# The order of the 25 node tiles in each layer of a graph network, turned round

### What does this kernel compute?

```python
for l in range(L):
    ht = jnp.einsum('nd,rdo->nro', h, W_rel[l])
    msg = ht[src, etype]
    h_rel = jax.ops.segment_sum(msg, dst, num_segments=n)
    h_rel = h_rel + h @ W_loop[l] + b_rel[l]
    z = (h @ W_gat[l]).reshape(n, H, DH)
    el = jnp.sum(z * attn_l[l], axis=-1)
    er = jnp.sum(z * attn_r[l], axis=-1)
    e = jax.nn.leaky_relu(el[src] + er[dst], 0.2)
    m = jax.ops.segment_max(e, dst, num_segments=n)
    ex = jnp.exp(e - m[dst])
    denom = jax.ops.segment_sum(ex, dst, num_segments=n)
    alpha = ex / denom[dst]
    h_gat = jax.ops.segment_sum(alpha[:, :, None] * z[src], dst, num_segments=n)
    h_gat = h_gat.reshape(n, D) + b_gat[l]
    hc = jnp.concatenate([h_rel, h_gat], axis=1) @ W_fuse + b_fuse
    if l == 0:
        avg = jnp.full((n, 1), tw_mean, dtype=hc.dtype)
        gate = jax.nn.sigmoid(jnp.concatenate([hc, avg], axis=1) @ W_gate + b_gate)
        hc = hc * gate
    h = jax.nn.relu(hc)
# the output: layernorm(x + h)
```

### What was edited?

The rank of a node is rewritten before it is used as the row of the node in the ranked list: tile number q becomes 24 - q, and the place within the tile stays. So the tile of the 53 nodes of the lowest degrees and the 75 empty places is the first of a layer, and the tile of the highest degrees is the last. It costs three more small DVE instructions in the setup, and one more small buffer. Everything that follows (start of each node's edges, number of gathers per tile, node ids for the stores) is computed from the ranked list and so follows by itself.

```diff
@@ -126,6 +126,7 @@
         rank = sb("rank", [P, T])
         rank_u = sb("rank_u", [P, T], U32)
+        in_tile = sb("in_tile", [P, T], U32)
         start_u = sb("start_u", [P, T], U32)
@@ -1226,7 +1227,11 @@
             step(v.tensor_copy(starts[:], ps_cnt[:, 128:128 + T]))
             v.tensor_copy(meta_nat[:, :, M_START], starts[:])
-            v.tensor_copy(rank_u[:], rank[:]).then_inc(s_rank, 1)
+
+            step(v.tensor_copy(in_tile[:], rank[:]))
+            step(v.tensor_scalar(in_tile[:], in_tile[:], P - 1, None, ALU.bitwise_and))
+            step(v.tensor_scalar(rank[:], rank[:], -1.0, float(NP_ - P), ALU.mult, ALU.add))
+            v.scalar_tensor_tensor(rank_u[:], in_tile[:], 2.0, rank[:], ALU.mult, ALU.add).then_inc(s_rank, 1)
```

### What does the profiler show before the change?

One profiled execution on the slowest core, in us unless ns is written; L12 is line 12 of the kernel. 1 busy time (PEld: TensorE's weight loads), 2 busy tenths in 40 slices (PEclk: granted clock), 3 DMA queues, 4 the chain that ended last, 5 costly groups with the idle time before them and its releaser, 6 DMA issues.

```text
span 3655.3 us, 19643 instructions
## 1 busy us (share of the span) xinstructions
PE 688.1 (19%) x1896; PEld 364.2 (10%) x1896; DVE 2408.4 (66%) x3225; ACT 430.8 (12%) x844; POOL 2529.9 (69%) x2681
## 2 busy tenths in 40 slices
PE   6750111122212221011111112121000000000000
PEld 5420000011101110000000001010000000000000
DVE  6505767677666763676667756673676777877786
ACT  4350011111111111010111111111000000000000
POOL 0057777777777764777777777774777777777774
PEclk9885555555555555555555556565555555555555
DMA  5694454454445553555445445554533333333332
GB/s 203 233 357 99 128 150 150 150 150 150 150 150 160 161 165 113 111 146 150 150 150 150 150 153 169 150 169 134 107 105 105 106 105 104 104 105 105 104 104 58
DMA packets 153683, 517.16 MB, mean 141 GB/s; under 512 B 47272, under 2 KB 54648, under 8 KB 140864
## 3 DMA queue, kind: packets, MB, share of 16 engines
q0 software_dynamic: 132384, 452.73, 43.5%
q1 hardware_dynamic: 21280, 64.25, 4.8%
HBM read 351.66 MB, written 165.18 MB: 141 GB/s over the span
## 4 chain that ended last, share of the span: by engine, by line
POOL 46%; issue 30%; DVE 9%; DMA 5%; PE 3%; POOLq 3%; DVEq 1%; SPq 1%; ACT 0%; ACTq 0%; PEldq 0%
POOL meta_nat L611 19%; POOL late L611 15%; POOL scratch L611 10%; DVE acc L1382 3%; DMA scratch<-table,stage_tail 1%; DMA late<-table,stage_mid 1%; PE ps_table L919 1%; DVE late L1378 1%; DVE scratch L1378 1%; PE ps_cnt L970 1%; POOL table L690 1%; POOLq L353 1%; DMA meta_nat<-table,stage_head 1%; POOL ell L575 1%; POOL meta_ranked L565 1%
## 5 line engine op out<-in xcount | busy, mean ns | idle before, releaser
L611 POOL DMA_INDIRECT meta_nat<-table,stage_head x1200 | 1137.8, 948 | 393.6 <-issue 371.9
L611 POOL DMA_INDIRECT late<-table,stage_mid x768 | 727.4, 947 | 233.9 <-issue 232.4
L611 POOL DMA_INDIRECT scratch<-table,stage_tail x558 | 528.8, 948 | 172.9 <-issue 172.3
L1061 PE MATMUL ps_mix<-ident,hr 128*128 128x128 f32 x75 | 35.4, 472 | 2121.8 <-DVE hg L1401 2121.8
L823 ACT ACTIVATE ps_cnt<-logit 128x68 f32<-128x68 f32 x192 | 44.4, 231 | 2947.3 <-DVE logit L1364 2947.3
L1382 DVE TENSOR_REDUCE acc<-meta_nat 128x132 f32<-128x2112 f32 x75 | 291.2, 3883 | 7.7
L1372 DVE TENSOR_REDUCE acc<-meta_nat 128x128 f32<-128x2048 f32 x75 | 283.1, 3775 | 0.0
L1085 PE MATMUL ps_table<-wrel,hT 128*128 128x512 f32 x400 | 270.1, 838 | 0.0
L1354 DVE TENSOR_TENSOR raw<-late,er_cur 128x64 f32<-128x64 f32 x48 | 12.8, 267 | 372.2 <-DMA late<-table,stage_mid 372.2
L1061 PEld LDWEIGHTS ps_mix<-ident,hr 128*128 128x128 f32 x75 | 13.6, 181 | 2171.0 <-DVE hg L1401 2171.0
L1354 DVE TENSOR_TENSOR raw<-meta_nat,er_cur 128x64 f32<-128x64 f32 x75 | 20.0, 266 | 304.8 <-DMA meta_nat<-table,stage_head 302.2
(11 more groups left out here) (187 smaller groups left out, 1771.6 us busy)
## 6 DMA issues: line engine op xcount, KB each, us to landing
table<-rows SPq DMA_DIRECT2D x50, 1040.0 KB, 5.8
meta_nat<-table,stage_head POOLq DMA_INDIRECT x1200, 2.8
late<-table,stage_mid POOLq DMA_INDIRECT x768, 2.8
scratch<-table,stage_tail POOLq DMA_INDIRECT x558, 2.8
meta<-meta_ranked POOLq DMA_DIRECT2D x1, 3250.0 KB, 30.1
xin<-in_x SPq DMA_DIRECT2D x48, 64.0 KB, 4.4
table<-rows,stage_id POOLq DMA_INDIRECT x50, 7.9
late<-in_dst SPq DMA_DIRECT2D x1, 402.8 KB
```

The costliest lines, as they stand in the source:

```text
L611: pool.indirect_dma_start(out=slots[b][:, k, :], out_offset=None, in_=table[l % 2], in_offset=bass.IndirectOffsetOnAxis(ap=index, axis=0)) ...
L1061: pe.transpose(mix[0], hr[:], ident[:])
```

### How long did it take before?

| | before |
|---|---|
| median of 3 runs | 3663.73 us |
| profiled execution, its own time | 3656.87 us |
| its span | 3655.3 us |
| POOL busy | 2529.9 us (69%) |
| DVE busy | 2408.4 us (66%) |
| gathers into H, into M1 and M2, into T (all three layers) | 1200, 768, 558 |
| mean of one gather on POOL | 948, 947, 948 ns |

### Faster or slower?

The kernel now needs 0.92% more time.

| | before | turned round |
|---|---|---|
| median | 3661.95 us (4 runs, 3658.16 to 3663.75) | 3694.14 us (4 runs, 3693.82 to 3699.05) |
| span of the profiled execution | 3655.3 us | 3692.3 us |
| POOL busy | 2529.9 us | 2534.6 us |
| gathers into H, M1 and M2, T | 1200, 768, 558 | 1200, 768, 558 |

The ratio is 1.0092, with a 95% interval of 1.0075 to 1.011: slower by about 32 us, and by the interval anything from 27 to 40 us.

A forecast was written before the change was run, and what follows sets the result against it. POOL's gathers, one every 1.25 us, were taken to bound the layers. 3663.7 us plus 27 for H waits, 0 for drains and 0.7 for setup gave 3691 us; the forecast was 3690 us, range 3674 to 3702.

The forecast's parts named there:

- The number and the cost of the gathers stay: In the layers, POOL's gathers keep their number and their cost of 1.25 us each; only its waiting places change.
- The H waits: POOL's waits for the single H buffer: 7.5 and 3.8 us behind tiles 0 and 1, less 2.4 before; 27 us in all.
- The drains: From a layer's last gather to the next layer: 0 to +2 us per layer, about 3 us back in the last; together about 0.
- The prediction's own sum for the drain after: At a layer's end: 7.9 us until the last T group starts, 11.6 us to its end, then 22.3 us: 41.8 us.
- 0 to +2 us: The change counted for the drain at the end of each layer, against 39.2 us before.
- an earlier landing (38 us): At a layer's end: if the largest tile's last T group lands sooner, the drain is some 38 us instead of 41.8.
- the 3 us to be given back for a normalization: In the last layer, the small tile's drain held a normalization between its two groups; turning round gives about 3 us back.
- the strongest way to a faster time: Short H waits at a layer's start and the last T group landing after 3 us: about 3655 us; faster given 0.05.
- The setup: Three more dependent DVE instructions of some 0.2 us on the path to the scatter: +0.7 us.

### Why was the prediction right, and which term it had too small?

The main cause: POOL (GpSimd), which issues one gather every 1.25 us and bounds the layers, waits for the single buffer of a tile's first 16 gathers. Behind a tile with few further gathers it must wait until DVE (VectorE) has summed that buffer. Before, the tile of the lowest degrees stood last, where nothing follows it; turned round, it and the next stand first in each layer, with no stores of finished tiles to fill the time. In the profiled executions these waits went from 7.2 to 35.1 us, 28.0 of the 37.0 us by which the spans differ (3655.3 and 3692.3 us). The medians differ by 32 us (3661.95 and 3694.14 us), with an interval of 27 to 40 us that holds both. With a second such buffer the turned order took 3659.2 us, 1.0008 of the time before, and the order of before 3644.0 us: the distance between the orders fell from 32 to 15 us, about by half. In the traces 6.4 us of waits behind the first tile were left, and the drains, the stretches from the last gather of a layer to the next layer, still differed. With the two tiles of the lowest degrees alone moved to the front, the waits were as large as in the full turn (38.0 us against 37.2, both with the usual 0.3 us in front of each gather) and the kernel was 18 us slower; with all the others turned and these two left at the end, it took 3658.1 us, ratio 1.0005.

Point by point:

- **The number and the cost of the gathers stay.** Their number does (1200, 768 and 558). Their mean was 1 to 3 ns longer after, and POOL's busy time 4.7 us. The six other kernels have 2528.5 to 2536.3 us, and not by their order: with the second buffer the turned order had 2529.6 us and the order of before 2536.3 us. So it is the spread of executions, not the change.
- **The H waits, predicted 8.9 us a layer net and 27 us in all.** Measured 28.0 us: 8.3 and 4.0 us behind the first two tiles (0.3 of it the usual gap), for which the prediction had 7.5 and 3.8 us. The rule "15.0 us from the last gather of a first group to the next tile, less 1.25 us for each gather or store in between" held within 0.7 us. A part of what the first of the two waits had more came from the single empty row: with an empty row for each partition it was 7.7 to 7.8 us instead of 8.2 to 8.5 us.
- **The drains, predicted "together about 0".** This is the step that failed. They cost 6.3 us: +3.9, +3.9 and -1.5 us in the three layers. The prediction's own sum for the drain after, 41.8 us, was nearly met in the first two layers (43.1 and 40.6 us), but against the 39.2 us before it already meant +2.6 us; "0 to +2 us" lay between that and an earlier landing (38 us), which did not come. And only the drain of the first layer was read from the trace; it was taken for the second as well, which before the change had 36.7 us. In the last layer the 3 us to be given back for a normalization between the two groups of the small tile fit: 0 to +2 less 3 is -3 to -1 us, and -1.5 us came. But two errors met there: before, the normalization held DVE for 4.9 us between the two groups, not 3, and the large last group cost more than the count had.
- **What the late landing was.** The prediction took the 7.9 us from the last gather of the largest tile to the start of DVE's work on it as it found them (8.2 us at the end of the first layer after). They come from the one empty row that every partition fetches once its node has no more edges, which is nearly the whole of this tile's last ten gathers. With an empty row of its own for each partition these gathers land after 2.7 instead of up to 8.2 us, the three drains together fall from 123.8 to 106.9 us, and the turned order takes 1.0052 of the time before instead of 1.0092. The same edit in the order of before changes nothing that can be measured (0.9997): there the largest tile stands first, and POOL does not wait for its landing. With the empty rows apart the first two drains are alike in both orders (72.1 us together turned round, 73.1 us in the order of before), so a large last tile is no burden in itself; the last drain is shorter turned round (34.8 against 40.7 us), where the normalization no longer stands between two groups. The prediction had named, as the strongest way to a faster time, short H waits together with a landing after 3 us; here the landing was made that short, and the H waits kept the kernel slower all the same.
- **The setup, predicted +0.7 us.** The first gather came 1.9 us earlier, not later (276.9 against 278.8 us). The other kernels put it anywhere from 276.7 to 278.8 us, so 0.7 us can't be seen here.

The predicted shift was 28 us; measured were 32 us between the medians and 37 us between the two profiled executions. Of its terms the drains were 6 us too small and the H waits 1 us; the setup and the spread of POOL's busy time, which no order explains, are the rest of the 37 us.

The landing of an undisturbed gather of 128 rows of 1040 bytes is 2.8 us in the median of every such group on the page. The Trainium skill, in "DMA: Bandwidth & Descriptors", section "Anatomy of one DMA — SWDGE (gpsimd) path", has a fit of about 2.0 us and the bytes over 436e3 per us for a DMA that GpSimd issues; an estimate by it is 2.0 + 133120 / 436000 = 2.3 us. The measured 2.8 us decides, and the 8.2 us of the gathers of one shared row lie far outside of it.

The same skill, in "Trainium Kernel Development and Optimization", section "Best Practices", says "Double-buffer for performance". This case agrees: the second buffer was worth 0.34% or 12 us in the order of before (ratio 0.9966), and 0.84% or 31 us in the turned order (1.0092 without it, 1.0008 with it).

### What carries over to other kernels?

Where one engine issues transfers in order and one buffer is refilled per item, compare the time from its last transfer to its release with the work that the issuer has in between; the items that have too little of it belong where nothing follows them, or the buffer belongs doubled. The last item of a stage should not be chosen by its size alone: read in the trace what its last transfers wait for. Look at padding that all partitions fetch from one address: in this kernel it cost nothing that could be measured where the padded tile opened a layer, and some 13 us where it ended all three, and a row of its own for each partition removed that.

### What was not expected of the hardware?

- Ten gathers in a row, 1.25 us apart, whose 128 rows are almost all the same row of HBM land 4.3 to 8.2 us after their issue, and the last of them is waited for until 8.2 us after its start; with an empty row for each partition they land after 2.7 to 2.8 us. The gathers of the first tile in the turned order, with 75 empty places of 128, land after 3.1 us at the least and 3.4 us in the median, and after 2.7 and 2.8 us with the empty rows apart. That gathers land late when nearly all of their 128 rows are the same one is what this shows; by what mechanism, no run here tells.
- From the issue of the last output store to the end of the span there were 5.3 to 10.1 us in eight profiles of kernels whose ends are nearly alike (5.3 us with the second H buffer in the order of before, 9.8 us before). Differences of less than 5 us between two single profiles mean little for that reason, and the ratios of many runs decide.
